# Loads in parts, the order of ScalarE's first work, and two jobs for GpSimd at the starts of four stages

## What was changed

Stage3 splits its one load into: the columns of biases and gains (semaphore cols_in); wq, wk, wv and bv of the first four heads (four0); rope and two mask parts (w_in); wo and bo (out_in); and the same for the other three groups of heads (four1 to four3). Each reader waits for what it reads. In Stage4 the root of the norm comes ahead of the clearing of the keys on ScalarE, and ScalarE scales the queries' bias in place of VectorE. GpSimd casts the selector in both mixtures. In the mixture of four, GpSimd adds h3 to x once the last tile of the norm is written, and behind that cast. Stage0 keeps its order.

```diff
 class ChannelAttention:
     def scalar(self, e):
         e.wait_ge(self.kit.load.ident, DMA)
-        self.clear_keys(e, 0)
-        self.clear_keys(e, 1)
-        self.ln.scalar(e)
         self.begin_scalar(e)
         self.clear_keys(e, 2)
         self.clear_keys(e, 3)
 class Stage4(ChannelAttention):
     def begin_scalar(self, e):
+        self.ln.scalar(e)
         e.wait_ge(self.s.loaded, self.LOADED)
+        e.activation(self.q_bias, self.cols[:, 0:1], ACT.Copy, scale=HD8 ** -0.5).then_inc(self.s.extra, 1)
         e.copy(self.band, self.band32).then_inc(self.s.extra, 1)
+        self.clear_keys(e, 0)
+        self.clear_keys(e, 1)
     def begin_vector(self, e):
-        e.wait_ge(self.s.loaded, self.LOADED)
-        e.tensor_scalar(self.q_bias, self.cols[:, 0:1], HD8 ** -0.5, None, ALU.mult).then_inc(self.s.extra, 1)
+        pass
 class Route:
+    def gpsimd(self, e):
+        e.wait_ge(self.s.sel_in, DMA)
+        e.tensor_copy(self.selector, self.sel32).then_inc(self.s.selector, 1)
     def scalar(self, e):
         s = self.s
-        e.wait_ge(s.sel_in, DMA)
-        e.copy(self.selector, self.sel32).then_inc(s.selector, 1)
         e.wait_ge(s.route, 2)
 class WideFFN:
     def gpsimd(self, e):
-        pass
+        self.route.gpsimd(e)
 class Stage3Mixture(WideFFN):
     def gpsimd(self, e):
         x = self.kit.x
+        self.src_normal(e, NT - 1)
+        super().gpsimd(e)
         for t in range(NT):
             e.tensor_tensor(x[:, t, :], x[:, t, :], self.h3[:, t, :], ALU.add).then_inc(self.s.x_done, 1)
 class Stage3:
+    def wait_tables(self, e):
+        e.wait_ge(self.s.w_in, 3 * DMA)
+    def wait_four(self, e, group):
+        s = self.s
+        e.wait_ge((s.four0, s.four1, s.four2, s.four3)[group], 4 * DMA)
+    def load_four(self, e, group):
+        s, A, cols = self.s, self.kit.A, slice(group * 4 * HD3, (group + 1) * 4 * HD3)
+        sem = (s.four0, s.four1, s.four2, s.four3)[group]
+        for w, n in zip(self.w, ("wq", "wk", "wv")):
+            e.dma_start(w[:, :, cols], A[f"L1_ffn_{n}"].rearrange("(c p) d -> p c d", p=P)[:, :, cols]).then_inc(sem, DMA)
+        e.dma_start(self.bv_row[:, cols], A["L1_ffn_bv"][cols].partition_broadcast(P)).then_inc(sem, DMA)
     def sync(self, e):
-        for buf, view in self.loads:
-            e.dma_start(buf, view).then_inc(self.s.w_in, DMA)
+        s, A = self.s, self.kit.A
+        e.dma_start(self.cols, A["w_l3_cols"]).then_inc(s.cols_in, DMA)
+        self.load_four(e, 0)
+        e.dma_start(self.rope, A["c_rope"]).then_inc(s.w_in, DMA)
+        for i in range(2):
+            own = slice(i * S, (i + 1) * S)
+            e.dma_start(self.mask[own], A["c_causal"][own, :, own]).then_inc(s.w_in, DMA)
+        e.dma_start(self.wo, A["L1_ffn_wo"].rearrange("(h p) d -> p h d", p=P)).then_inc(s.out_in, DMA)
+        e.dma_start(self.bo_row, A["L1_ffn_bo"].partition_broadcast(P)).then_inc(s.out_in, DMA)
+        for group in range(1, 4):
+            self.load_four(e, group)
     def values_tensor(self, e, m):
+        if b == 0 and i == 0:
+            self.wait_four(e, group)
     def out_tensor(self, e, n):
+        if n == 0:
+            e.wait_ge(self.s.out_in, 2 * DMA)
     def tensor(self, e):
         self.turned.tensor(e, self.y_there)
         e.wait_ge(self.s.copies_a, NBLK * DC)
-        self.wait_weights(e)
     def values_vector(self, e, m):
+        if group < 4 and i == 0:
+            self.wait_four(e, group)
     def vector(self, e):
         self.ln.vector(e, nothing)
         self.ln1.vector(e, self.h_there)
-        self.wait_weights(e)
+        self.wait_tables(e)
+        e.wait_ge(self.s.cols_in, DMA)
     def scalar(self, e):
         self.ln.scalar(e)
         self.ln1.scalar(e)
-        self.wait_weights(e)
+        e.wait_ge(self.s.cols_in, DMA)
         self.turned.scalar(e)
     def gpsimd(self, e):
         for pT in self.pT:
             e.memset(pT, 0.0).then_inc(s.zeroed, 1)
-        self.wait_weights(e)
+        e.wait_ge(s.out_in, 2 * DMA)
```

More of the change, by code:

```diff
@@ L1793, in __init__ @@
                                 "rotated scored masked top exps recip normal turned pt_copy attended ot_copy "
[L1794 to L1805, removed]
+                                "outed bo added zeroed cols_in out_in four0 four1 four2 four3")
+        self.w = [sbuf(f"l3_{n}", [P, DC, H3 * HD3]) for n in ("wq", "wk", "wv")]
+        self.wo = sbuf("l3_wo", [P, H3, D])
+        self.cols = cols = sbuf("l3_cols", list(A["w_l3_cols"].shape))
         self.bias = (cols[:, 8:24], cols[:, 24:40])
-        self.rope = loaded("l3_rope", [P, 2, BANK], A["c_rope"])
+        self.rope = sbuf("l3_rope", [P, 2, BANK])
         self.mask = sbuf("l3_mask", [P, TPB, S])
[L1809 to L1813, removed]
+        self.bv_row = sbuf("l3_bv", [P, H3 * HD3])
+        self.bo_row = sbuf("l3_bo", [P, D])
         self.yT = sbuf("l3_yT", [P, DC, N_TOK])
@@ L1839, in __init__ @@
         self.turn_bank = kit.bank(3)[:, 0:D].rearrange("p (i n) -> p i n", i=2)
-    def wait_weights(self, e):
-        e.wait_ge(self.s.w_in, DMA * len(self.loads))
-    def sync(self, e):
-        for buf, view in self.loads:
-            e.dma_start(buf, view).then_inc(self.s.w_in, DMA)
+    def wait_tables(self, e):
[9 more added lines that the diff above has]
+        e.dma_start(self.bv_row[:, cols], A["L1_ffn_bv"][cols].partition_broadcast(P)).then_inc(sem, DMA)
+    def sync(self, e):
+        s, A = self.s, self.kit.A
[9 more added lines that the diff above has]
+            self.load_four(e, group)
     def h_there(self, e, t):
```

## The program it belongs to

```python
x = x + _L1_ffn_ref(_layernorm(x), ...)            # large causal attention, then mixture of four
x = x + _L2_xattn_ref(_layernorm(x), ctx, ...)     # band attention
...
x = x + _L3_ffn_ref(_layernorm(x), ...)            # mixture of eight

def _L1_ffn_ref(hidden_states, ...):
    a = _attention(_layernorm(hidden_states, ln1_w, ln1_b), wq, bq, wk, bk, wv, bv, wo, bo)   # 16 heads of 128, rotary, causal
    h = hidden_states + a
    m = _moe(_layernorm(h, ln2_w, ln2_b), w_gate, we1, be1, we2, be2)
    return h + m

def _moe(h, w_gate, we1, be1, we2, be2):
    raw = softmax(x @ w_gate)
    top_vals, top_idx = top_k(raw, 2)
    comb = zeros((t, 4)).at[arange(t)[:, None], top_idx].add(softmax(top_vals))
    hmid = gelu(einsum('td,edi->tei', x, we1) + be1[None])
    return einsum('te,ted->td', comb, einsum('tei,eid->ted', hmid, we2) + be2[None])
```

## The kernel as it stood

| what | value |
|---|---|
| median of 3 runs | 2936.22 us (2930.12 to 2941.35) |
| the profiled execution: its own time | 2933.63 us |
| the profiled execution: its span | 2931.5 us |
| PE busy | 2591.4 us (88%) |
| DVE busy | 1989.7 us (68%) |
| ACT busy | 1508.9 us (51%) |
| POOL busy | 1188.3 us (41%) |
| chain that ended last | PE 57%, DVE 21%, ACT 9%, POOL 4%, DMA 3%, issue 3%, SPq 1% |
| mean granted TensorE clock | 0.949 of full speed |

### One profiled run, no edit

One profiled execution on the slowest core, in us unless ns is written; L12 is line 12 of the kernel. 1 busy time (PEld: TensorE's weight loads), 2 busy tenths in 40 slices (PEclk: granted clock), 3 DMA queues, 4 the chain that ended last, 5 costly groups with the idle time before them and its releaser, 6 DMA issues.

```text
span 2931.5 us, 51566 instructions
## 1 busy us (share of the span) xinstructions
PE 2591.4 (88%) x19148; PEld 1554.9 (53%) x19262; DVE 1989.7 (68%) x4322; ACT 1508.9 (51%) x2965; POOL 1188.3 (41%) x1350
## 2 busy tenths in 40 slices
PE   5999898499999999859999999897799965689999
PEld 2555455345455555545666666655566632444557
DVE  8888325799999999955565665546577759753221
ACT  2555312299999999926666666422244445421110
POOL 6220001578888888803232323301677753100000
PEclk9999999899999999979999999898799987889999
DMA  5433100055555666530000000100433310020000
GB/s 125 73 70 63 34 0 20 6 105 111 113 115 113 115 113 116 110 140 1 1 1 1 1 1 1 43 1 9 75 66 64 64 61 1 1 84 1 7 8 15
DMA packets 376537, 150.24 MB, mean 51 GB/s; under 512 B 282688, under 2 KB 370880, under 8 KB 375296
## 3 DMA queue, kind: packets, MB, share of 16 engines
q1 hardware_dynamic: 376288, 146.95, 23.7%
HBM read 58.03 MB, written 15.47 MB: 25 GB/s over the span
## 4 chain that ended last, share of the span: by engine, by line
PE 57%; DVE 21%; ACT 9%; POOL 4%; DMA 3%; issue 3%; SPq 1%; another core or an unknown queue 1%; POOLq 0%; DVEq 0%; ACTq 0%
PE psum L1089 11%; ACT l_probs_i L1683 8%; PE psum L1878 8%; DVE l_mx L1619 8%; PE psum L1110 7%; PE psum L365 5%; PE psum L1921 4%; PE psum L1870 4%; PE psum L345 3%; PE psum L326 3%; DVE l_nmax L409 2%; PE psum L1911 2%; POOL l_probs_t L1776 2%; PE psum L1891 1%; PE psum L329 1%
## 5 line engine op out<-in xcount | busy, mean ns | idle before, releaser
L1619 DVE TENSOR_REDUCE l_mx<-psum 128x1 f32<-128x512 f32 x1024 | 630.6, 678 | 18.9 <-remote 17.9
L1683 ACT ACTIVATE l_probs_i<-psum,l_mx,l_sq 128x1024 uint8<-128x1024 f32 x512 | 611.0, 1199 | 25.4 <-PE psum L1515 24.5
L1776 POOL CAST l_probs_t<-l_probs_x 128x2048 bf16<-128x2048 uint8 x256 | 483.7, 1890 | 40.7 <-DMA l_probs_x<-l_probs_i 27.0
L479 ACT ACTIVATE l_probs<-psum 128x512 f32<-128x512 f32 (+1 forms) x512 | 250.5, 541 | 324.0 <-PE psum L345 324.0
L409 DVE TENSOR_REDUCE l_nmax<-psum 128x2 f32<-128x512 f32 (+1 forms) x512 | 293.8, 615 | 80.1 <-PE psum L329 55.4
L1528 PEld LDWEIGHTS psum<-l_v_nat,l_probs_t 128*128 128x128 bf16 x4096 | 241.2, 97 | 186.4 <-POOL l_probs_t L1776 12.0
L1089 PE MATMUL psum<-l_yT,l_up 128*128 128x512 f32 (+2 forms) x640 | 289.9, 601 | 2.6 <-DMA l_down<-w_l_d 1.8
L2025 ACT ACTIVATE l_swapped<-psum,l_cols 64x512 f32<-64x512 f32 x256 | 174.6, 682 | 207.6 <-PE psum L1878 204.4
L1528 PE MATMUL psum<-l_v_nat,l_probs_t 128*128 128x16 bf16 x4096 | 245.0, 170 | 7.7 <-POOL l_probs_t L1776 7.1
L1964 DVE SCALAR_TENSOR_TENSOR l_by_cos<-psum,l_cols,l_rope 128x512 f32<-128x512 f32 x128 | 96.1, 751 | 221.5 <-ACT l_swapped L2025 182.6
L2085 POOL TENSOR_TENSOR l_q<-l_by_cos,l_swapped 128x512 f32<-128x512 f32 x64 | 81.2, 1268 | 325.9 <-DVE l_swapped L1966 325.9
(11 more groups left out here) (354 smaller groups left out, 4864.8 us busy)
## 6 DMA issues: line engine op xcount, KB each, us to landing
l_q_stack<-l_parts_dram SPq DMA_DIRECT2D x192, 64.0 KB
l_k_stack<-l_parts_dram SPq DMA_DIRECT2D x192, 64.0 KB
l_probs_x<-l_probs_i SPq DMA_TRANSPOSE x256, 2.7
l_parts_dram<-l_parts0q SPq DMA_DIRECT2D x16, 192.0 KB, 2.9
l_parts_dram<-l_parts0k SPq DMA_DIRECT2D x16, 192.0 KB, 2.1
l_parts_dram<-l_parts1q SPq DMA_DIRECT2D x16, 192.0 KB, 4.8
l_parts_dram<-l_parts1k SPq DMA_DIRECT2D x16, 192.0 KB, 3.9
x_res<-x SPq DMA_DIRECT2D x4, 512.0 KB, 5.6
```

Source lines behind the costliest of these rows:

```text
L479: e.activation(self.probs[m % 6][:, a, :], self.kit.bank(3 + u % 3)[:, 0:2 * w], ACT.Exp).then_inc(s.weights, 1)
L1619: e.tensor_reduce(self.mx[:, n % 4, b:b + 1], self.kit.bank(u % MAX_RING), AX.X, ALU.max).then_inc(s.maximum, 1)
L1683: e.activation(self.probs_i[n % RING][:, half * HALF:(half + 1) * HALF], self.kit.bank(3 + 2 * (u % 2), 2), ACT.Exp, bias=self.mx[:, n % 4 ...
L1776: e.tensor_copy(self.probs_t[n % RING].rearrange("p (c two) n -> p c two n", two=2), pairs).then_inc(s.whole, 1)
```

## Expected

The prediction took TensorE's waits at four stage starts as the only thing changed, each gain reaching the end whole: 11.3 + 1.3 + 2.4 + 5.0 = 20.0 us, so 2936.2 becomes 2916 us, range 2908 to 2926.

## Measured

The kernel now needs 0.76% less time.

The kernel after takes 2914.99 us (median of 5 runs, 2906.59 to 2919.74) against 2936.22 us before (median of 5, 2930.12 to 2941.94): a ratio of 0.9924 with a 95% interval of 0.9901 to 0.9947, 21.2 us by the medians.

The account below looks back on a forecast made before the run.

Parts of the forecast that it names:

- four starts: Stage starts where TensorE waits for a norm, a load or the ranking of experts; gains 11.3, 1.3, 2.4 and 5.0 us.
- The 11.3 us for that start: Large causal attention: with columns loaded first, ScalarE's copies follow the transposes and end near 1293.9 instead of 1305.2 us.
- The 1.3 us for the band attention: Band attention: with four clears behind root, bias and band, ScalarE reaches the first query copy near 2049.4 instead of 2050.64.
- The 2.4 us for the mixture of four: Mixture of four: copies wait for a load until 1892.42; gate products begin at 1893.8 instead of 1896.23 us.
- The 5.0 us for the mixture of eight: Mixture of eight: VectorE's 5.94 us wait for the exponential, behind the selector's load and cast, goes; 5.0 us counted.
- The 0.8 us set aside for GpSimd's cast: Mixture of eight: GpSimd's cast running beside VectorE's ranking may cost it about 0.8 us.
- strongest way to the other side: Large causal attention: small weight pieces fill the DMA queue slowly, holding TensorE and GpSimd beyond 1305 us; whole about 2945 us.

## Review

### Why the prediction was right

The forecast was 2916 us, from 2908 to 2926, as the sum of four starts: 11.3 + 1.3 + 2.4 + 5.0 = 20.0 us. The kernel takes 2914.99 us, 21.2 less than before, and 2912.61 in a second group of runs, 0.72% less than the kernel before beside it. The direction and the size hold. That the sum comes within 1.2 us is in part luck: the interval of the measured gain goes from 15.6 to 29.1 us, and the stages miss their terms to either side (the large causal attention gave 10.6 us of 11.3, the mixture of eight 6.7 to 7.4 of 5.0).

The main cause is the large causal attention's start, where ScalarE's copies and TensorE's first products no longer wait for all 10 MB of the stage's loads. With the loads in parts alone the kernel takes 2919.27 us against 2934.12 (ratio 0.9956, 0.9942 to 0.9970), and the stage 600.8 us instead of 612.0; with everything but the parts the stage is back at 611.8 us and the kernel at 2921.50. In all eight profiled executions the stage has one of these two lengths, unless TensorE is made to wait for all loads: 611.8 to 612.0 us with one load and one wait, 600.8 to 601.4 with the parts.

- The 11.3 us for that start: 11.2 us measured (the first values product 21.9 us behind the norm's reciprocal instead of 33.1), and 10.6 of them reach the end of the stage. The reason given, that the copies start with the columns and that the first heads' weights are there in time, was right in both halves. Starting the copies with the columns is worth 3.8 us of the stage by itself, while the weights come in the same pieces: with TensorE made to wait for all loads it takes 608.2 us. The other 6.8 us need the first four heads' weights ahead of the rest.
- The 1.3 us for the band attention, held down by four clears of the keys on ScalarE: the first query copy came 1.4 us earlier in the first trace (13.1 us behind the barrier instead of 14.5), and 1.6 to 2.0 us in the four later ones with the new order. The clears take 7.31 us and hold the copy until 2035.41, while the product has been ready since 2029.7. The first scores came 29.3 to 30.3 us behind the barrier instead of 31.5 to 32.5. What of it the stage keeps is not settled: it takes 367.0, 367.0 and 368.6 us with the old order and 363.1 to 367.8 with the new one, 2.5 us less on average, with 4.7 us between the executions of the new order. No run changed this stage alone.
- The 2.4 us for the mixture of four: the gate products began 2.3 us earlier (9.75 us behind the reciprocal instead of 12.06). The stage gave 2.3 us in the first trace and 2.1 to 3.5 in the others. The path to it has two parts that the forecast named: the copies still begin when the last load lands (8.2 us behind the reciprocal, 8.3 before), and the transposes are done by then, since the norm takes 5.25 us instead of 10.59. That the stage gave the same 2.3 us is luck. In both executions of the change the gate products were also shorter (12.04 us instead of 13.65: in their first 2 us the granted clock was 0.99, where it was 0.50 before). The first selected product so came 32.0 us behind the reciprocal instead of 35.9, that is 3.9 us earlier, and 1.7 of them were lost right behind it, where the clock was 0.58 instead of 1.00 for 3 us. In three executions of kernels with the short norm and a full clock there the stage kept all that it had at the first selected product, 2.1 to 3.5 us; with the cast alone added to the kernel before, the load landed 1.6 us later, the clock was low there too, and the stage was 1.1 us longer.
- The 5.0 us for the mixture of eight is the term that was mis-sized. To the first selected product the gain is what had been counted: from the end of the gate products 13.9 to 14.4 us with the cast on GpSimd, 19.0 to 19.2 on ScalarE. The 0.8 us set aside for GpSimd's cast beside VectorE's ranking were 0.3 in the first execution of the change (one VectorE operation took 0.59 us, the same one 0.29 before) and 1.4 in the second (one took 1.55 us beside the cast, the same one 0.19 in the first). But the whole stage is 6.7 to 7.4 us shorter (327.3 to 328.0 us against 334.7), and the rest of it lies behind the first selected product: eight of the up products there took 5.63 us at a granted clock of 0.59 before and 3.60 us at 1.00 in the second execution of the change. The forecast held that what a start gives back reaches the end whole; it had no term for the clock. The first execution of the change showed only 2.7 us (332.0), with gate products of 11.54 us instead of 8.48.
- The forecast's strongest way to the other side, pieces that fill the queue slowly and hold TensorE at each group, did not come. The queue did block: the issue of bo lasted 5.46 us, and the last piece was issued at 1289.98. TensorE reached the first values product at 1293.11 all the same, only 1.06 us idle behind ScalarE's last copy, and up to 1370 us no engine waited for a load.

One point stays open. With the cast back on ScalarE and the rest of the change kept, the mixture of eight is 7.5 us longer in the trace (334.8 against 327.3), but the kernel takes 2913.59 us (ratio 0.9927, 0.9911 to 0.9942), as short as the change itself (0.9928, 0.9909 to 0.9946). The two intervals together leave room for some 7 us of difference (an estimate from their widths), so a loss of the 5.0 us counted is neither seen nor excluded. With the cast alone added to the kernel before, the time falls (0.9980, 0.9966 to 0.9993). The runs of one kernel spread over 4.5 to 20 us, and stretches that no edit touches vary by 5 us, so the value of the cast rests on the second of these two ratios and on the stage's length in the traces: 334.7 to 335.1 us in three with the cast on ScalarE, 327.3 to 328.0 in four with it on GpSimd and 332.0 in the one with slow gate products.

### What to carry to other kernels

At the start of a stage, ask of each engine which of its loads it needs for its next instruction, and give those their own semaphore and the head of the queue: waiting for all loads at once cost this stage 10.6 us, of which an early bias table alone would have brought back 3.8. Read a gain at a start from the engine that comes last there, as with the four clears that kept 7 us of earlier products down to 2 or less, and look for the load or cast that stands in one engine's order ahead of an operation that others wait for. Compare stage by stage at fixed marks when the whole varies by more than the term that is looked for.

### What the runs showed of the hardware

The granted clock changes what a wait is worth. In the kernel before, TensorE stood idle for 4.97 us ahead of the transposes of the shares in the mixture of eight, its clock was 0.59 in the 6 us from the first selected product on, and eight up products (those with the up weights) took 5.63 us. With the cast on GpSimd, in the second execution of the change, it stood idle for 0.48 us there, the clock was 1.00, and eight took 3.60: that is the 2 us and more which the stage gained beyond the ranking. Six of the eight executions go this way: three with the cast on ScalarE have 4.69 to 4.97 us of idle time and 5.63 to 5.85 us for the eight, three with it on GpSimd 0.15 to 0.77 us and 3.60. But the last idle time does not decide alone. It was 1.98 us in the first execution of the change, behind slow gate products, and the eight took 5.27; it was 1.91 us with the cast alone added to the kernel before, and they took 3.60. In the mixture of four, 1.11 us of it stood ahead of a low clock in the change, 1.56 us ahead of a full one before. No run set the idle time alone, so what makes the clock fall is not isolated here. "TensorE: Matmul & The Clock Gate" of the Trainium skill (Part 1, The HAM clock gate) has the array fall to half its rate after idle time and rise after sustained work. The windows of 3 us in the mixture of four agree with its two levels, 1.2 and 2.4 GHz: 0.50 all through the gate products before, 1.00 from 4.3 us behind them on.

The same clock makes stretches that no edit touched longer in one execution than in another. The gate products of the mixture of eight took 8.48 to 8.67 us in six executions, 9.46 in one and 11.54 in one, the last with a mean granted clock of 0.60 where 0.81 to 0.84 was seen in the others that are shown; it belongs to a kernel that took 8.48 us in its other profile. The same section of the Trainium skill says that the count of slow products varies from run to run for one kernel, which agrees.

Two engines met in the mixture of four: a norm instruction of VectorE took 811 ns (median) beside GpSimd's additions and 402 ns without them. "SBUF — State Buffer" of the Trainium skill (SBUF: two separate sides) says that one of the two blocks fully while the other holds the shared port pair, and this doubling agrees. The norm became 5.3 us shorter by it, and the next products began only 2.3 us earlier, because a load held ScalarE's copies until 8.2 us behind the reciprocal.

One queue takes only so much ahead. Before, the four first loads of 2 MB each were issued within 2.8 us and the issue of the 24 KB behind them lasted 15.76 us, until 1289.09; wv landed at 1289.0. With pieces, the issue behind 4.5 MB lasted 5.46 us. A small load that others need belongs ahead of the large ones, since behind them it is not even issued.
